# Tiles 0 and 1 in written-out orders per engine; gate weights made ternary by comparisons

### What does this kernel compute?

```python
def xattn(v, k, bias, x1, x2, num_heads):          # B, D, L = 16, 128, 256; 8 heads
    kv = vr[:, :, :, None, :] * x2r[:, :, None, :, :]              # the 64 pairs of heads
    y = irfft(rfft(kv, n=2 * L) * k_f, n=2 * L)[..., :L]           # causal convolution
    y = y + kv * skip
    return einsum('bhijl,bhil->bhjl', y, x1r)

def bit_linear(x, w, b):
    gamma_x = clip(max(abs(x), axis=-1), 1e-05, None); scale_x = 127.0 / gamma_x
    x_dq = clip(round(x * scale_x), -128.0, 127.0) / scale_x
    gamma_w = clip(mean(abs(w)), 1e-05, None)
    w_dq = clip(round(w / gamma_w), -1.0, 1.0) * gamma_w
    return einsum('bsd,hd->bsh', x_dq, w_dq) + b

x = x + xattn(layernorm(x), k, fside, ctx, ctx, 8)
h = layernorm(x)
x = x + bit_linear(silu(bit_linear(h, gate_w, gate_b)) * bit_linear(h, val_w, val_b), out_w, out_b)
```

### Which lines change?

The steps -3 to 1 are replaced by a `prologue` for each engine, an order written out by hand; steps 2 to 15 stay as they were but for details. In the prologue VectorE takes tile 0's mean and variance (bn_stats) and its normalisation, and makes its pairs. The gate weight no longer passes through rounding and clip: VectorE compares it with plus and minus half its mean size. The value weight is done in halves, with its clip on GpSimd. The bias stays raw; instead of two passes over it, the seeds get a factor that holds the weight's scale, made for each tile by one more VectorE instruction on 128x2 elements. The loads are reordered. The sum of absolute values of the gate weight goes from VectorE to ScalarE.

```diff
+            def prologue():                       # VectorE
+                moments_first()
+                normalise_first()
+                kv_first(0)
+                kv_first(1)
+                product(0, 0, 0)
+                product(0, 0, 1)
+                add_half(0, 0, 0)
+                product(0, 0, 2)
+                weight_scale(0)
+                product(0, 0, 3)
+                add_half(0, 0, 1)
+                below_gate()
+                product(1, 1, 0)
+                product(1, 1, 1)
+                ternary_gate(0)
+                mixed(0, 0)
+                weight_scale(1)
+                product(1, 1, 2)
+                max_x(0, 0)
+                eps2(0)
+                ternary_gate(1)
+                scale_x(0, 0)
+                seed_val(0, 0, 0, v_bank)
+                product(1, 1, 3)
...
+            def below_gate():
+                dve.wait_ge(half_ready, 2)
+                dve.tensor_scalar(w_clip[:, 0, :], w_raw[:, 0, :], gate_half[:, 0:1], None,
+                                  ALU.is_lt).then_inc(gate_below, 1)
+            def ternary_gate(half):
+                dve.wait_ge(gate_below, 1)
+                dve.scalar_tensor_tensor(halves(w_t[:, 0, :], half), halves(w_raw[:, 0, :], half),
+                                         gate_half[:, 1:2], halves(w_clip[:, 0, :], half),
+                                         ALU.is_gt, ALU.subtract).then_inc(gate_wt_done, 1)
...
-            def scale_bias():
-                for n in range(2):
-                    cols = slice(n * HIDDEN, (n + 1) * HIDDEN)
-                    dve.tensor_scalar(bias_rep[:, cols], bias_rep[:, cols], inv_gam[:, n:n + 1],
-                                      QMAX, ALU.mult, ALU.mult).then_inc(bias_ready, 1)
...
+                dve.tensor_scalar(inv_xg[:, u, :], seed_gam[:, :], inv_x[:, :], None,
+                                  ALU.mult).then_inc(inv_ready, 1)       # in scale_x, each tile
...
+            def prologue():                       # ScalarE, its second part
+                abs_sum(1)
+                normalise1(3, 1)
+                skip_factors(1, 1)
+                evacuate_vT(3, 1)
+                round_val(0)
+                centre2(0, 0)
+                round_val(1)
+                act.wait_ge(inputs_in, 48)
+                centre1(4)
+                dequant_scales(0, 0)
+                quantise_x(0, 0)
+                seed_gate(0, 0, 0, g_bank)
+                ternary_val(0)
+                evacuate_xqT(0, 0)
...
+            def prologue():                       # GpSimd, its last part
+                clip_val(0)
+                pool.wait_ge(c_in[1], 16)
+                mask_context(2, 0)
+                clip_val(1)
+                rstd2_of(0)
+                add_half(1, 1, 0)
+                rstd1_of(4)
...
                 if at(t, 2):
-                    pe.wait_ge(wt_done, 2)
+                    pe.wait_ge(gate_wt_done, 1)
+                    pe.wait_ge(val_wt_done, 1)
```

More of the change, by code:

```diff
@@ L128, in build @@
         step_gam = sb("step_gam", [P, 3])
+        seed_gam = sb("seed_gam", [P, 2])
+        gate_half = sb("gate_half", [P, 2])
+        stats0 = sb("stats0", [P, 6])
+        moments0 = sb("moments0", [P, 2])
+        ve0 = sb("ve0", [P, 1])
+        rstd0 = sb("rstd0", [P, 1])
         bias_rep = sb("bias_rep", [P, 2 * HIDDEN])
@@ L183, in build @@
         inv_gam_ready = sem("inv_gam_ready")
[L184 to L187, removed]
+        wabs_o_done = sem("wabs_o_done")
+        gate_below = sem("gate_below")
+        gate_wt_done = sem("gate_wt_done")
+        val_rounded = sem("val_rounded")
+        val_clipped = sem("val_clipped")
+        val_wt_done = sem("val_wt_done")
+        out_rounded = sem("out_rounded")
+        out_clipped = sem("out_clipped")
+        out_wt_done = sem("out_wt_done")
+        seed_gam_ready = sem("seed_gam_ready")
+        half_ready = sem("half_ready")
+        stats0_ready = sem("stats0_ready")
+        moments0_ready = sem("moments0_ready")
+        ve0_ready = sem("ve0_ready")
+        rstd0_ready = sem("rstd0_ready")
+        v0_ready = sem("v0_ready")
+        kv0_ready = sem("kv0_ready")
         banks_open = sem("banks_open")
@@ L247, in at, with pipeline @@
             return isinstance(t, int) and t in peeled
-        def pipeline(eng, step, drain):
+        def pipeline(eng, prologue, step, drain):
             def peeled(ts):
@@ L261, in pipeline, with halves @@
             drain()
+        def halves(w, half):
+            return w.rearrange("p (c h q) -> p c h q", c=HALVES, q=UNIT)[:, :, half, :]
         def row(all_, t):
@@ L294, in store @@
                 sp.dma_start(row(out_d, t), res[:, u, :]).then_inc(stored[u], 16)
[L297 to L312, removed]
+            def prologue():
+                load_x(0).then_inc(x_in[0], 16)
+                sp.dma_start(ident[:, :], ident_d).then_inc(ident_in, 16)
+                load_ct(0).then_inc(ct_in[0], 16)
+                load_toep(0, 0)
+                load_x(1).then_inc(x_in[1], 16)
+                sp.dma_start(w_raw[:, 0, :], gw_d).then_inc(w_in[0], 16)
+                load_c(0).then_inc(c_in[0], 16)
+                load_ct(1).then_inc(ct_in[1], 16)
+                sp.dma_start(blocks[:, :], blocks_d).then_inc(consts_in, 16)
+                sp.dma_start(skip_all[:, :], skip_d).then_inc(consts_in, 16)
+                sp.dma_start(w_raw[:, 1, :], vw_d).then_inc(w_in[1], 16)
+                load_toep(1, 1)
+                load_xt(0, 0)
+                sp.dma_start(bias_rep[:, :], bias_d.partition_broadcast(P))\
+                  .then_inc(bias_in_sem, 16)
+                load_c(1).then_inc(c_in[1], 16)
+                sp.dma_start(w_raw[:, 2, :], ow_d).then_inc(w_in[2], 16)
+                sp.dma_start(ob[:, :], ob_d.partition_broadcast(P)).then_inc(ob_in, 16)
+                for t in range(START):
+                    step(t, t, 0, lambda tile: 0 <= tile < TILES)
             def step(t, u, g, active):
@@ L327, in drain @@
                     store(t, t % 2)
-            pipeline(sp, step, drain)
+            pipeline(sp, prologue, step, drain)
             for u in range(2):
@@ L364, in add_half, with clip_val @@
                                    src[:, UNIT:], ALU.add).then_inc(sum4_done, 1)
+            def clip_val(half):
+                pool.wait_ge(val_rounded, half + 1)
+                pool.tensor_scalar(halves(w_clip[:, 1, :], half), halves(w_round[:, 1, :], half),
+                                   ROUND + 1, ROUND - 1, ALU.min, ALU.max)\
+                    .then_inc(val_clipped, 1)
             def mask_context(t, u):
                 wait(pool, mix_in_psum, t - 1)
-                pool.wait_ge(v_ready, t + 1)
+                if at(t, 0):
+                    pool.wait_ge(v0_ready, 1)
+                else:
+                    pool.wait_ge(v_ready, t)
                 pool.tensor_tensor(vc[:, u, :], v[:, u, :], row(c_all, t),
@@ L380, in rstd1_of @@
             def rstd1_of(t):
-                pool.wait_ge(square1_ready, t + 1)
+                pool.wait_ge(square1_ready, t)
                 pool.tensor_tensor(ve1[:, :], var1[:, :], eps[:, :], ALU.add)\
                     .then_inc(var1_ready, 1)
-                rstd(ve1[:, :], rstd1[:, :], var1_ready, rstd1_ready, t + 1)
+                wait(pool, v_ready, t - 1)
+                rstd(ve1[:, :], rstd1[:, :], var1_ready, rstd1_ready, t)
+            def prologue():
+                pool.wait_ge(moments0_ready, 1)
+                pool.tensor_tensor(ve0[:, :], moments0[:, 1:2], eps[:, :], ALU.add)\
+                    .then_inc(ve0_ready, 1)
+                rstd(ve0[:, :], rstd0[:, :], ve0_ready, rstd0_ready, 1)
+                rstd1_of(1)
+                pool.wait_ge(ct_in[0], 16)
+                kv_half(1, 1, 0)
+                rstd1_of(2)
+                kv_half(1, 1, 1)
+                pool.wait_ge(c_in[0], 16)
+                mask_context(0, 0)
+                mask_context(1, 1)
+                pool.wait_ge(ct_in[1], 16)
+                kv_half(2, 0, 0)
+                rstd1_of(3)
+                kv_half(2, 0, 1)
+                clip_val(0)
[5 more added lines that the diff above has]
+                rstd1_of(4)
             def rstd2_of(t):
@@ L391, in step @@
             def step(t, u, g, active):
-                if active(t - 1) and not at(t, 1):
+                if active(t - 1):
                     add_half(t - 1, 1 - u, 1)
@@ L408, in step @@
                     rstd2_of(t - 1)
-                if active(t) and not at(t, 0):
-                    add_half(t, u, 0)
-                if active(t + 3) and not at(t, -2, -1):
+                add_half(t, u, 0)
+                if active(t + 3):
                     rstd1_of(t + 3)
@@ L426, in drain @@
                 quantise_hidden(t - 1, 1 - u, hq_b)
-            pipeline(pool, step, drain)
+            pipeline(pool, prologue, step, drain)
         @block.scalar
```

(161 more changed lines are left out.)

192 lines of the change are left out of this document (70 added, 122 removed).

### What did one profiled run look like?

The page is one execution under the profiler, slowest core; times in us unless marked ns, Lnnn a source line. Parts: engine busy times, 40 slices in busy tenths (PEclk is TensorE's granted clock), DMA queues, the critical chain, the costliest instruction groups (busy, mean ns, idle before and its releaser), DMA issues.

```text
span 200.7 us, 3805 instructions
## 1 busy us (share of the span) xinstructions
PE 179.7 (90%) x914; PEld 106.7 (53%) x914; DVE 167.1 (83%) x368; ACT 154.5 (77%) x329; POOL 150.6 (75%) x150
## 2 busy tenths in 40 slices
PE   1887676899879999999999999999999999999773
PEld 1743422636346565646565656565656565667462
DVE  0078999489999898899889988998989898988972
ACT  4558778489989797888889887979795848498631
POOL 0479978498689898979898989898989696342220
PEclk9999996699999999999999999999999999999998
DMA  5999625000006110431033102410111010000001
GB/s 169 270 411 397 196 78 180 3 26 28 26 28 200 38 54 26 139 101 52 28 106 129 52 26 82 153 52 26 53 29 55 27 52 0 29 0 28 0 30 55
DMA packets 11537, 17.24 MB, mean 86 GB/s; under 512 B 1408, under 2 KB 7936, under 8 KB 11008
## 3 DMA queue, kind: packets, MB, share of 16 engines
q1 hardware_dynamic: 11520, 17.05, 25.8%
HBM read 14.95 MB, written 2.10 MB: 85 GB/s over the span
## 4 chain that ended last, share of the span: by engine, by line
PE 39%; POOL 21%; issue 18%; DVE 7%; ACT 6%; DMA 5%; SPq 2%; POOLq 1%; DVEq 0%; ACTq 0%
POOL kv L350 9%; PE y_a L927 5%; PE y_b L927 5%; DMA w_raw<-in_vw 5%; POOL sum L363 4%; PE o_bank L1037 4%; PE mix_bank L961 3%; PE v_bank L1018 3%; PE g_bank L1018 3%; PE y_a L925 3%; PE y_c L927 3%; POOL x_all L377 3%; POOL rstd L343 3%; DVE bias_rep L793 2%; DVE w_clip L784 2%
## 5 line engine op out<-in xcount | busy, mean ns | idle before, releaser
L350 POOL TENSOR_TENSOR kv<-vT,ct_all 128x1024 f32<-128x1024 f32 x32 | 69.4, 2170 | 1.9 <-ACT vT L485 1.9
L363 POOL TENSOR_TENSOR sum<-prod 128x512 f32<-128x512 f32 x29 | 36.9, 1274 | 12.4 <-DVE prod L645 12.3
L455 ACT ACTIVATE silu_g<-g_bank,scales 128x512 f32<-128x512 f32 x30 | 20.5, 683 | 12.8 <-PE v_bank L1018 12.8
L927 PE MATMUL y_a<-kv,toep 128*128 128x512 f32 x48 | 25.2, 606 | 3.2 <-DVE prod L645 2.3
L343 POOL TENSOR_TENSOR rstd<-ve,minus_half 128x1 f32<-128x1 f32 x32 | 17.7, 552 | 12.3 <-DVE ve L683 11.0
L927 PE MATMUL y_b<-kv,toep 128*128 128x512 f32 x48 | 26.0, 624 | 0.7 <-DVE prod L645 0.7
L719 DVE TENSOR_SCALAR v_bank<-bias_rep,inv_x 128x512 f32<-128x512 f32 x30 | 22.6, 754 | 1.2 <-DVE hid L726 0.2
L726 DVE TENSOR_TENSOR hid<-v_bank,silu_g 128x512 f32<-128x512 f32 x30 | 20.5, 683 | 2.8 <-ACT silu_g L455 2.7
L472 ACT ACTIVATE g_bank<-bias_rep,inv_x 128x512 f32<-128x512 f32 x30 | 20.5, 684 | 0.6 <-ACT silu_g L455 0.2
L731 DVE TENSOR_REDUCE hmax<-hid 128x1 f32<-128x1024 f32 x16 | 19.4, 1210 | 0.0
L1018 PE MATMUL v_bank<-w_t,xqT 128*128 128x512 bf16 x60 | 18.3, 388 | 0.9 <-DVE v_bank L719 0.9
(11 more groups left out here) (130 smaller groups left out, 389.8 us busy)
## 6 DMA issues: line engine op xcount, KB each, us to landing
x_all<-in_x SPq DMA_DIRECT2D x8, 256.0 KB, 3.0
toep<-in_toep SPq DMA_DIRECT2D x16, 128.0 KB, 2.1
ct_all<-in_ct SPq DMA_DIRECT2D x8, 256.0 KB, 3.2
c_all<-in_c SPq DMA_DIRECT2D x8, 256.0 KB, 3.5
xt<-in_xt SPq DMA_DIRECT2D x16, 128.0 KB, 2.2
out<-res SPq DMA_DIRECT2D x16, 128.0 KB, 1.8
w_raw<-in_gw SPq DMA_DIRECT2D x1, 1024.0 KB, 7.3
w_raw<-in_vw SPq DMA_DIRECT2D x1, 1024.0 KB, 9.4
```

The costliest lines, as they stand in the source:

```text
L350: pool.tensor_tensor(o.rearrange("p (i b j) -> p i b j", i=NH, j=NH), vT[:, u, half * P:(half + 1) * P].rearrange("p (b i) -> p i b", i=NH ...
L363: pool.tensor_tensor(sum4[:, u, half * UNIT:(half + 1) * UNIT], src[:, 0:UNIT], src[:, UNIT:], ALU.add).then_inc(sum4_done, 1)
L455: act.activation(silu_g[:, half * UNIT:(half + 1) * UNIT], bank_[:, :], ACT.Silu, scale=scales[:, u, 0:1]).then_inc(silu_done, 1)
L927: pe.matmul(bank_[:, :], toep[:, u, 0:P], k[:, half, cols], start=(half == 0), stop=True).then_inc(y_ready, 1)
```

### How fast was the old version?

| | before |
|---|---|
| median of the runs | 204.78 us |
| profiled execution, its own time | 202.5 us |
| its span | 200.7 us |
| PE busy | 179.7 us (90%) |
| DVE busy | 167.1 us (83%) |
| ACT busy | 154.5 us (77%) |
| POOL busy | 150.6 us (75%) |
| busy tenths of DVE, first 12 of 40 slices | 007899948989 |

### Did it help?

Change in run time: +3.4%.

The changed kernel took 210.97 us (median; 210.64 to 211.49) against 203.97 us of the kernel before beside it: a ratio of 1.0343, 95% interval 1.0276 to 1.041. It is slower, where a gain was forecast. The profiled execution took 210.75 us, with a span of 209.0 us (before: 202.5 and 200.7).

A forecast was written before the change was run, and what follows sets the result against it. The prediction took TensorE to set the loop's pace (busy 59.95 of 60 us), leaving only the fill to gain: 204.78 - 4.0 (fill) + 0.2 (new instruction) = 201.0 us, between 198.0 and 204.4 us.

The forecast's parts named there:

- the 4 us that it was to gain: Fill: tile 0's first gate and value matmuls run earlier, so the first hidden product starts 4 us earlier.
- The price of the instruction: Each tile: the new 128x2 instruction takes about 0.2 us and delays the seeds.
- The slack of VectorE: Loop: VectorE has 5.1 us of slack in 60, so the new instruction is charged 0.2 us in all.
- The way to the other side: Fill's 4 us lost to blocking orders, plus 0.2 us in 14 loop tiles: 207.6 us; slower by over 1% had chance 0.12.
- The first hidden product: Fill: placed near 34.6 us, against 38.61 us before, 4 us earlier.
- the comparisons: Fill, VectorE: the added weight comparisons, estimated at 4.2 us from the 1.76 us clip.
- tile 0's pairs: Fill: made on VectorE in about 2.6 us, against 2.14 us a half on GpSimd, in time VectorE was idle.
- TensorE's clock: From 30 to 40 us, granted clock 0.66 before; a shorter wait there helps a little, left out of the sum.

### Why was the prediction wrong?

The main cause of the slower outcome is the new 128x2 instruction that VectorE runs once per tile. Without it (and without the weights' scale, which it puts into the seeds) the changed kernel took 203.54 us, 0.5% above the kernel before; added alone to the kernel before, it gave 209.75 us, 3.3% above, against 3.4% for the whole change. It lengthens each tile by 0.44 us (10.25 to 10.69 us). The second miss is the fill: the 4 us that it was to gain did not come.

- **The price of the instruction.** It was priced at about 0.2 us, with no row named for it. It holds VectorE for 0.50 us, since it does not end before GpSimd's add of 512 columns: it ends at 91.20 us and the add at 91.18 us. In the last tile but one it took 0.42 us and ended with the add again; in the last, where GpSimd was done 0.03 us after its start, it took 0.22 us. Two instructions of one element in its place hold VectorE for 0.24 us under the same add and give a tile of 10.44 us. So of the 0.46 us between the tile with the instruction (10.69) and without it (10.23), about 0.25 us are the wait for GpSimd, and 0.21 us is what the two instructions that do not wait still cost. The price could have been read from the kernel before, whose line L777 runs once on 128x2 and once on 128x1, each time while GpSimd makes pairs:

```profile
16.04 2.12 POOL L350 TENSOR_TENSOR kv<-vT,ct_all 128x1024 f32<-128x1024 f32 x1
17.20 0.98 DVE L777 TENSOR_SCALAR step_gam<-gam 128x2 f32<-128x2 f32 x1
...
40.72 2.13 POOL L350 TENSOR_TENSOR kv<-vT,ct_all 128x1024 f32<-128x1024 f32 x1
41.89 0.13 DVE L777 TENSOR_SCALAR step_gam<-gam 128x1 f32<-128x1 f32 x1
```

  On 128x2 it took 0.98 us and ended with the pairs (18.18 and 18.16 us); on 128x1 it took 0.13 us under them. The Trainium skill, page "SBUF — State Buffer", section "SBUF: two separate sides", says that VectorE and GpSimd share one pair of memory ports, which a VectorE instruction takes if it runs in a mode that uses both ports or has two inputs in SBUF; whichever engine starts first holds the pair for a whole instruction while the other blocks. The rows agree, by 0.59 us against 0.22 us. The page "VectorE: DVE Perf Modes" of the Trainium skill, section "What auto-detection actually checks", lets an instruction with one tensor as source use both ports if source and destination are in SBUF and their outermost sizes above one are both even or equal. 128x2 meets that; 128x1 has no size above one, for which the section gives no rule. That the cut into 128x1 ended the wait fits, but no run here shows the mode itself.

- **The slack of VectorE.** VectorE was taken to have 5.1 us of slack in each 60 us of the loop, because it was busy for 54.9, and so only 0.2 us in all was charged for the instruction. This is the step that failed most: the instruction cost 7.4 us by the times with and without it (5.9 us by their ratios to the kernel before), and 7.1 us added alone to the kernel before. The waits that the profile names show how little of that idle time was a wait at all. The waits of VectorE from 60 to 180 us in the kernel before (us in total, times, longest us):

```profile
DVE range_x L697 <- POOL rstd L343: 2.9, 8, 0.5
DVE res L760 <- POOL x_all L377: 1.0, 3, 0.5
```

  These are 3.9 of the 10.5 us that its busy time leaves in 120 us; the rest are gaps of some ten to a hundred nanoseconds ahead of single instructions, for which the profile names no wait. Of the 3.9 us most stayed: in the change the wait for the root is still 2.8 us, only the 1.0 us for the result was taken up. The idle time of a tile, worked out from busy time and tile time, is 0.87 us before and 0.88 us in the change: on balance the instruction filled none of it. Of 0.50 us put on VectorE 0.46 us came out in the tile, and of 0.24 us 0.21. VectorE did not set the new pace alone. The chain of work from 80 to 103 us ran on TensorE throughout before; in the changed kernel, from 84 to 110 us, it runs on GpSimd and VectorE by turns (pairs, root, range, the new instruction, hidden, product, sum). VectorE waits there for GpSimd's root, and GpSimd for VectorE's products, which it did for longer in the change (second row) than before:

```profile
POOL sum L363 <- DVE prod L645: 10.7, 11, 1.6
POOL sum L400 <- DVE prod L744: 16.8, 12, 2.1
```

  So these two engines together stood almost as near their limit as TensorE, which was busy for 59.95 of 60 us and had hidden that. That they form such a ring is read from the chain; no run changed GpSimd's work in the loop to test it.

- **The way to the other side.** The forecast named it: blocked orders in the fill and the instruction in the loop's chain, at 0.2 us in 14 tiles, 207.6 us in all. The mechanism was right, and the size was less than half of the measured 0.44 us.

- **The fill.** The first hidden product was placed at 34.6 us, 4 us earlier than before; it came at 39.84 us, 1.2 us later (without the instruction at 39.04 us, still 0.4 us later). The work itself was sized fairly: the comparisons took 1.27, 2.47 and 1.28 us, 5.0 us against 4.2, and tile 0's pairs 2.36 against 2.6. What failed was adding durations along one engine where four in-order lists wait for one another. VectorE waited 3.47 us for the gate weight's sum, which TensorE held behind a transpose whose input ScalarE could not write before a GpSimd product; 2.44 us for GpSimd's reciprocal root, behind a product of 1.69 us and a clip of 1.04 us; and GpSimd 4.74 us for a square that ScalarE kept behind tile 0's quantisation. With the instruction dropped, these three moved forward and two warm-up products more, the first hidden product started at 34.50 us and the kernel took 197.85 us, a ratio of 0.9736 (0.9641 to 0.983). So a gain of the size that was forecast could be had in the fill, though by orders other than those written; the orders as written lost it, and the loop took 5.8 us on top. How much of it belongs to each move stays open, but for the root: with it alone moved, and the instruction dropped, the first hidden product came 1.3 us earlier and the time went only from 203.54 to 203.28 us.

- **TensorE's clock.** The forecast left the clock out of its sum. TensorE idled for 6.49 us before 34.25 us, and the granted clock from 30 to 40 us was 0.51, near the lower of its two levels of 1.2 and 2.4 GHz (0.66 before). Two passes of a convolution then took 2.08 us, where they take 1.02 us at a granted clock of 1.00; but the same convolution took 2.08 us in the kernel before too, at 33.18 us. What the clock added to the loss was not tried and stays open.

### What carries over to other kernels?

Before an instruction is added to a loop, read the engine's slack from the waits that the profile names, not from its busy share: here the idle time between small instructions took up none of the added work. Ask of each wait, too, whether the engine that is waited for waits in its turn for this one. A tiny instruction is not priced by its size: look at what GpSimd does in the same moment, and look for a row of exactly that shape, which this kernel had. When the orders of several engines are written by hand, follow each wait back through the lists of the other engines; one short instruction behind a blocked one costs the whole wait. Here, with the new instruction left out, moving a few of them took the kernel from 203.54 to 197.85 us.

### What did the runs show of the hardware that was not expected?

A multiplication of two numbers per partition waited for a GpSimd add to end (0.59 us, and 0.22 us with GpSimd done), and one of one number did not (0.20 us). Not every instruction of that size waits: in the kernel before a reciprocal of 128x2 took 0.17 us while GpSimd made pairs, and the multiplication of 128x2 right behind it 0.98 us. The block works both ways and on larger instructions too. In the changed kernel the first half of the gate comparison took 2.47 us while GpSimd made pairs and the second half, the same work, 1.28 us; and GpSimd's product of 128x256, 0.73 us in the loop, took 1.69 us beside that second half.

TensorE was slow at the start in some executions and not in others: two passes of tile 0's convolution took 1.91 us in one kernel and 1.02 us in another, though the granted clock shows 1.00 from 0 to 20 us in both. The two have the same list on TensorE and differ only in where GpSimd makes tile 0's reciprocal root, so the order on TensorE does not decide it. And 2.25 us of idle time ahead of the first output projection was followed by a granted clock of 0.72 in one kernel and 1.00 in two others. What decides either stays open.
